# Cross attention: score maxima by two banks per reduction, values of two steps together

**Profiler page.** One profiled execution on the slowest core, in us unless ns is written; L12 is line 12 of the kernel. 1 busy time (PEld: TensorE's weight loads), 2 busy tenths in 40 slices (PEclk: granted clock), 3 DMA queues, 4 the chain that ended last, 5 costly groups with the idle time before them and its releaser, 6 DMA issues. The chain is left out here.

```text
span 1735.6 us, 29544 instructions
## 1 busy us (share of the span) xinstructions
PE 1531.3 (88%) x10917; PEld 833.4 (48%) x10941; DVE 1122.9 (65%) x2533; ACT 917.8 (53%) x1996; POOL 556.7 (32%) x692
## 2 busy tenths in 40 slices
PE   1667676599999999999999999699999998899998
PEld 1344343244444444444444544466666766544444
DVE  4745443487878787878878784556666655365554
ACT  1323233066677767677767767255555555343343
POOL 4010101121120303030303000578887788143331
PEclk9988887599999999999999999899999999799999
DMA  4222310803232323323222320000000000000001
GB/s 104 70 56 46 66 37 14 148 16 100 49 100 49 100 49 95 54 73 55 60 63 48 101 34 2 11 1 2 1 1 1 1 1 1 4 20 20 23 20 34
DMA packets 76978, 75.04 MB, mean 43 GB/s; under 512 B 12196, under 2 KB 66340, under 8 KB 75940
## 3 DMA queue, kind: packets, MB, share of 16 engines
q1 hardware_dynamic: 76836, 73.16, 19.1%
HBM read 42.47 MB, written 30.16 MB: 42 GB/s over the span
## 5 line engine op out<-in xcount | busy, mean ns | idle before, releaser
L1140 DVE TENSOR_REDUCE b_chunk_max<-psum 128x1 f32<-128x400 f32 (+1 forms) x1024 | 540.4, 570 | 161.4 <-PE psum L1346 154.2
L1275 ACT ACTIVATE b_prob<-psum 128x512 f32<-128x512 f32 (+1 forms) x832 | 450.4, 594 | 181.7 <-PE psum L1385 176.7
L1346 PE MATMUL psum<-k_stack,q_stack 128*128 128x400 bf16 (+1 forms) x1024 | 286.2, 343 | 21.0 <-DMA k_stack<-b_k_scratch 16.8
L1355 PE MATMUL psum<-b_prob,b_v_aug 128*32 128x256 f32 (+1 forms) x3328 | 265.8, 391 | 1.7 <-ACT b_prob L1275 0.4
L1385 PE MATMUL psum<-q_stack,k_stack 128*128 128x256 bf16 (+1 forms) x1664 | 253.8, 274 | 3.7 <-ACT b_prob L1275 3.3
L1385 PEld LDWEIGHTS psum<-q_stack,k_stack 128*128 128x128 bf16 (+1 forms) x1664 | 145.4, 99 | 122.8 <-ACT b_prob L1275 75.0
L1544 POOL TENSOR_SCALAR c_prob<-c_prob,c_rec 128x128 f32<-128x128 f32 (+1 forms) x256 | 192.5, 770 | 8.9 <-POOL c_kT L1553 8.3
L1959 DVE TENSOR_TENSOR e_hg<-e_gl,e_gate 128x512 f32<-128x512 f32 x124 | 123.4, 1018 | 88.3 <-PE psum L2007 83.9
L1627 DVE SCALAR_TENSOR_TENSOR c_turned<-psum,c_bias,c_tab 128x256 f32<-128x256 f32 x256 | 106.1, 476 | 112.0 <-PE psum L1760 112.0
L1662 ACT ACTIVATE c_prob<-psum,c_mneg 128x128 f32<-128x128 f32 (+1 forms) x256 | 104.3, 419 | 136.3 <-DVE c_mneg L1604 136.3
L1346 PEld LDWEIGHTS psum<-k_stack,q_stack 128*128 128x128 bf16 x1024 | 99.6, 98 | 131.9 <-DVE b_chunk_max L1140 97.4
(11 more groups left out here) (216 smaller groups left out, 1982.6 us busy)
## 6 DMA issues: line engine op xcount, KB each, us to landing
k_stack<-b_k_scratch SPq DMA_DIRECT2D x32, 600.4 KB, 10.2
b_k_scratch<-b_kparts SPq DMA_DIRECT2D x7, 1200.8 KB, 4.4
b_k_scratch<-b_kparts SPq DMA_DIRECT2D x7, 800.5 KB, 6.1
b_ctxT<-in_ctx SPq DMA_DIRECT2D x8, 600.4 KB, 11.9
e_w<-in_L_ffn_re_w SPq DMA_DIRECT2D x62, 64.0 KB, 1.9
a_scratch<-a_parts SPq DMA_DIRECT2D x16, 192.0 KB, 2.2
k_stack<-a_scratch SPq DMA_DIRECT2D x16, 192.0 KB, 4.7
q_stack<-b_q_scratch SPq DMA_DIRECT2D x32, 96.0 KB, 2.3
```

The source lines that it names most:

```text
L1140: nc.vector.tensor_reduce(out=chunk_max[:, half, q, column4(hh), c:c + 1], in_=max_bank(v)[:, 0:w], axis=AX.X, op=ALU.max).then_inc(max_do ...
L1275: nc.scalar.activation(prob[0:k, buf, par * 2 * T:(par + 1) * 2 * T], st_bank(v, par)[0:k, :], ACT.Exp, scale=HD ** -0.5).then_inc(exp_don ...
L1346: nc.tensor.matmul(max_bank(T_.now("unit"))[:, 0:hi - lo], queries_of(qst, h, slice(q * P, q * P + P)), keys_of(kst, h, slice(lo, hi)), st ...
L1355: last = nc.tensor.matmul(pv[32 * hh:32 * hh + 32, :], v_aug[0:k, kt, g * GH + hh, :], prob[0:k, buf, c:c + T], start=(kt == 0), stop=(kt ...
```

**Old kernel.**

| what | us |
|---|---|
| median of 3 runs | 1735.83 |
| span of the profiled execution | 1735.6 |
| TensorE / VectorE / ScalarE busy in the span | 1531.3 / 1122.9 / 917.8 |
| stretch 400 to 1060 us, cross attention: TensorE busy | 637.70 of 660 |
| same stretch: VectorE / ScalarE busy | 527.84 / 469.57 |
| same stretch: granted TensorE clock | 1.00 |
| units (L1346), busy in the stretch, x912 | 247.1 |
| values (L1355), x2972 | 237.5 |
| scores (L1385), x1486 | 226.3 |

**Reference program.**

```python
q = x @ Wq + bq;  k, v = jnp.split(y @ Wkv + bkv, 2, axis=-1)   # 16 heads of 8
attn = jnp.einsum('bhqd,bhkd->bhqk', q, k) * 8 ** -0.5          # (8, 16, 256, 1601)
attn = jax.nn.softmax(attn, axis=-1)
out = jnp.einsum('bhqk,bhkd->bhqd', attn, v)
out = out.transpose(0, 2, 1, 3).reshape(8, 256, 128) @ Wo + bo
```

**Patch.** A unit is now two products, each of 401 context rows in a PSUM bank of its own, and VectorE reduces both banks with one instruction; a group has 16 units, with two pairs of banks. The scores have two banks, one for each half. There are four buffers of exponentials, and the values of two steps are multiplied together, in even steps; in step 0 come those of the last step of the group before. The first unit of a step stands between the two halves of the scores.

```diff
-UNITS_B = QT * GH * 4
+PAIRS, PW = 2, 401
+PAIR_STARTS = [(0, 400), (800, 1200)]
+UNITS_B = QT * GH * PAIRS
-HEAD = 21
+HEAD = 11
+PBUFS = 4
+
+def values_of_step(n):
+
+    if n == 0:
+        return [KT - 1]
+    return [n - 2, n - 1] if n % 2 == 0 else []
...
-        MAX_BANKS, ST_BANKS = (2, 3, 4), (5, 6, 7)
+        def max_banks(n):
+            return psum[:, 2 + 2 * ((n - 1) % 2):4 + 2 * ((n - 1) % 2), 0:PW]
+
+        def st_bank(par):
+            return psum[:, 6 + par, :]
...
-                nc.vector.tensor_reduce(out=chunk_max[:, half, q, column4(hh), c:c + 1], in_=max_bank(v)[:, 0:w],
+                nc.vector.tensor_reduce(out=chunk_max[:, half, q, column4(hh), 2 * pair:2 * pair + 2], in_=max_banks(v),
                                         axis=AX.X, op=ALU.max).then_inc(max_done, 1)
...
-                    wait(act, pv_done, T_.now("step", 2))
-                    k, buf = tile_rows(n), (v - 1) % 2
+                    wait(act, pv_done, T_.now("step", PBUFS))
+                    k, buf = tile_rows(n), (v - 1) % PBUFS
...
-                wait(pe, max_done, T_.now("unit", 3))
+                wait(pe, max_done, T_.now("unit", 2))
...
+                for k, lo in enumerate(PAIR_STARTS[pair]):
+                    last = nc.tensor.matmul(max_bank(T_.now("unit"), k), queries_of(qst, h, slice(q * P, q * P + P)),
+                                            keys_of(kst, h, slice(lo, lo + PW)), start=True, stop=True)
+                last.then_inc(max_full, 1)
...
-                        wait(pe, exp_done, 2 * step - 1 + par - 3)
+                    def scores(par):
+                        wait(pe, exp_done, 2 * step - 1 + par - 2)
...
+                    scores(0)
                     for u in units[:1]:
...
                         unit(unit_group, u)
-                    if n == 1 and not first:
+                    scores(1)
+                    if n == 2 and not first:
 
                         pe.wait_ge(pv_copied, T_.now("group", -1))
...
-                    for u in units[1:2]:
-                        unit(unit_group, u)
+                    for kt in values_of_step(n):
+                        if pending:
+                            values(1 if n == 0 else n - kt)
+                    pending.append((g, n, (step - 1) % PBUFS))
                     it = prep_item(r, n, first, last)
                     if it:
                         item(*it)
-                    if pending:
-                        values()
-                    pending.append((g, n, buf, 1))
-                    for u in units[2:]:
+                    for u in units[1:]:
                         unit(unit_group, u)
```

More of the change, by code:

```diff
@@ L910, in cross_attention @@
         mparts = sb("b_mparts", [GH, 2, T], BF16)
-        prob = sb("b_prob", [P, 2, GH * T])
+        prob = sb("b_prob", [P, PBUFS, GH * T])
         pvs = sb("b_pvs", [P, T])
@@ L919, in cross_attention, with max_bank @@
         prep, pv = psum[:, 0, :], psum[:, 1, 0:T]
-        MAX_BANKS, ST_BANKS = (2, 3, 4), (5, 6, 7)
[L922 to L926, removed]
+        def max_bank(n, k):
+            return psum[:, 2 + 2 * ((n - 1) % 2) + k, 0:PW]
+        def max_banks(n):
+            return psum[:, 2 + 2 * ((n - 1) % 2):4 + 2 * ((n - 1) % 2), 0:PW]
+        def st_bank(par):
+            return psum[:, 6 + par, :]
         w_loaded, ones_set, half_stacked = pre.w_loaded, sem("b_ones_set"), sem("b_half_stacked")
@@ L1135, in unit @@
                 v = T_.up("unit")
-                q, c, hh = u // (4 * GH), u // GH % 4, u % GH
+                q, pair, hh = u // (PAIRS * GH), u // GH % PAIRS, u % GH
                 half = (T_.n["unit"] - 1) // UNITS_B % 2
-                w = CHUNKS[c][1] - CHUNKS[c][0]
                 dve.wait_ge(max_full, v)
-                nc.vector.tensor_reduce(out=chunk_max[:, half, q, column4(hh), c:c + 1], in_=max_bank(v)[:, 0:w],
+                nc.vector.tensor_reduce(out=chunk_max[:, half, q, column4(hh), 2 * pair:2 * pair + 2], in_=max_banks(v),
                                         axis=AX.X, op=ALU.max).then_inc(max_done, 1)
@@ L1270, in part @@
                     v = T_.up("step")
-                    wait(act, pv_done, T_.now("step", 2))
-                    k, buf = tile_rows(n), (v - 1) % 2
+                    wait(act, pv_done, T_.now("step", PBUFS))
+                    k, buf = tile_rows(n), (v - 1) % PBUFS
                     for par in range(2):
                         act.wait_ge(st_full, 2 * v - 1 + par)
-                        nc.scalar.activation(prob[0:k, buf, par * 2 * T:(par + 1) * 2 * T], st_bank(v, par)[0:k, :],
+                        nc.scalar.activation(prob[0:k, buf, par * 2 * T:(par + 1) * 2 * T], st_bank(par)[0:k, :],
                                              ACT.Exp, scale=HD ** -0.5).then_inc(exp_done, 1)
@@ L1341, in unit, with values @@
                 T_.up("unit")
-                wait(pe, max_done, T_.now("unit", 3))
-                q, c, hh = u // (4 * GH), u // GH % 4, u % GH
-                lo, hi = CHUNKS[c]
+                wait(pe, max_done, T_.now("unit", 2))
+                q, pair, hh = u // (PAIRS * GH), u // GH % PAIRS, u % GH
                 h = g * GH + hh
[L1346 to L1350, removed]
+                for k, lo in enumerate(PAIR_STARTS[pair]):
+                    last = nc.tensor.matmul(max_bank(T_.now("unit"), k), queries_of(qst, h, slice(q * P, q * P + P)),
+                                            keys_of(kst, h, slice(lo, lo + PW)), start=True, stop=True)
+                last.then_inc(max_full, 1)
+            def values(back):
+                g, kt, buf = pending.pop(0)
                 pe.wait_ge(exp_done, 2 * T_.now("step", back))
@@ L1379, in part @@
                     step = T_.now("step")
-                    k, buf = tile_rows(n), (step - 1) % 2
-                    for par in range(2):
-                        wait(pe, exp_done, 2 * step - 1 + par - 3)
+                    k = tile_rows(n)
+                    def scores(par):
+                        wait(pe, exp_done, 2 * step - 1 + par - 2)
                         for hh in (par, par + 2):
                             h = g * GH + hh
[L1385 to L1388, removed]
+                            last = nc.tensor.matmul(st_bank(par)[0:k, (hh // 2) * T:(hh // 2) * T + T],
+                                                    keys_of(kst, h, slice(n * P, n * P + k)),
+                                                    queries_of(qst, h, slice(0, T)), start=True, stop=True)
+                        last.then_inc(st_full, 1)
                     units = units_of_step(n) if units_left(r, n, last) else []
+                    unit_group = (g + 1) % 4 if n < M_STEP else (g + 2) % 4
+                    scores(0)
                     for u in units[:1]:
-                        unit_group = (g + 1) % 4 if n < M_STEP else (g + 2) % 4
                         if u == 0 and unit_group % 2 == 0:
@@ L1395, in part @@
                         unit(unit_group, u)
-                    if n == 1 and not first:
+                    scores(1)
+                    if n == 2 and not first:
                         pe.wait_ge(pv_copied, T_.now("group", -1))
-                    if n == 1 and r == 3:
+                    if n == 2 and r == 3:
                         pe.wait_ge(v_placed, T_.up("placed", 2 if first else 1))
-                    if n == 1 and r == 1:
+                    if n == 2 and r == 1:
                         pe.wait_ge(v_placed, T_.now("placed"))
-                    for u in units[1:2]:
-                        unit(unit_group, u)
+                    for kt in values_of_step(n):
+                        if pending:
+                            values(1 if n == 0 else n - kt)
+                    pending.append((g, n, (step - 1) % PBUFS))
                     it = prep_item(r, n, first, last)
@@ L1418, in _ @@
             parts_of_program(pe, T_, prologue, part)
-            pending[0] = pending[0][:3] + (0,)
-            values()
+            values(0)
             for it in (("pv", 3), ("attnT", 0), ("out", 0)):
```

**Outcome.** New time over old: 1.0101, so slower.

The changed kernel takes 1754.12 us (1753.51 to 1755.14), beside 1735.74 for the kernel before, each the median of four executions; the ratio is 1.0101, 95% interval 1.0087 to 1.0115. It is about 18 us slower.

A forecast was written before the change was run, and what follows sets the result against it. The prediction took TensorE, busy 637.7 of 660 us where the change acts, as the bound. Its sum was 1735.8 - 48 - 3 + 34 + 12 = 1731; it predicted 1730 us, 8 times in 10 between 1695 and 1765.

The forecast's parts named there:

- TensorE's path outside the two priced waits: Where the change acts, only TensorE's own time or new waits count; waits priced: score banks 34 us, maxima 12 us.
- Turns between full-array products and narrow ones: Values of two steps back to back save one turn, 0.25 us, six times in each of 32 groups: 48 us less.
- Waits for the two score banks: TensorE waits about 0.3 us for exponentials in 14 odd steps of each of 8 batches: 34 us more.
- Wait for the maxima at step 9: Transposes of the negated maxima wait 0.4 us more for the last reduction, 32 times: 12 us more.
- One reduction of two banks shortens the prologue: In the prologue, one reduction takes about 1.0 us instead of twice 570 ns: about 3 us less.

**Why the prediction was wrong.**

The forecast was 1730 us, 1695 to 1765, more likely faster than slower; measured are 1754 us against 1736, 18 slower. The time lies in the range, the direction is wrong. The sum was 48 us saved on turns and 3 in the prologue, against 34 us of waits for score banks and 12 for the maxima.

Two words for what follows. An item is a piece of preparation of the next batch, or of output, that TensorE does between the products of a step. A part is the time of one group, from one copy of its sums to the next; a batch has parts 0 to 3, part 0 holds the items that make the next batch's keys and queries, and in part 1, at step 9, a unit first needs the keys of the next batch.

- **The step that failed: that TensorE's path outside the two priced waits would stay as it was.** The forecast had no term for the keys, though the diff moves each item from ahead of the values to behind them, and the profile before already showed TensorE waiting 4.3 us for the keys in the stretch from 400 to 1060 us. **The longer wait for the keys is the main cause of the measured loss, some 11 of the 18 us:** with the reload of the keys cut short, the changed kernel took 1738.65 us instead of 1754.12, 15.5 us less, and the kernel before, cut in the same way, only 5 us less (1733.42 beside 1738.49). In the traces the same cut takes 14.5 us from part 1 of the changed kernel and 3.5 from that of the kernel before. The move of the item starts the transpose of the next x, from which the reload follows, 6.3 us ahead of the end of the group instead of 8.1; the reload is issued 1.3 us later, TensorE waits for it in seven groups and 13.7 us instead of four and 4.3, and behind the three longest waits its clock falls to 0.50. With the item put back ahead of the values 5.7 us of key waits are left and the clock does not fall; with the item alone moved behind them in the kernel before, there are 12.3 us of key waits and it takes 1743.4 us; with the values alone paired there, the key waits are 4.5 us.
- **Turns between full-array products and narrow ones, 48 us saved.** The size of one holds: the values of two steps take 1.01 us and one gap of 0.10, instead of 1.34. At 0.23 to 0.24 each, 192 times, that is 44 to 46 us. That it could be booked as a gain beside two waits is the second step that failed. With the values paired and nothing else changed, three banks each kept, the kernel took 1733.9 us, 3 less than before, since the bursts of scores and units then wait for banks. With the two banks each of the change and the reload cut short, pairs of values took 1738.65 us and single ones 1729.81: there the pairs cost some 9 us.
- **Waits for the two score banks, 34 us.** The mechanism is right and the size near: a wait of 0.36 us from start to start in an odd step without a second product. Over the seven full batches such waits come to 42 us in 105 places in TensorE's starts, against 4.5 us in 8 before; the forecast had 14 places a batch, and there are 15.
- **Wait for the maxima at step 9, 12 us more.** Right in kind: the scores ahead of the transposes now take 1.00 us to the next product, of which 0.78 is a wait (a trace with the last unit in an earlier step shows 0.22 in all), against 0.37 before (0.70 less 0.33). The difference of 0.41 was forecast as 0.4. In part 1 the key wait hides most of it.
- **One reduction of two banks shortens the prologue, 3 us.** Wrong, and it is a misreading of durations. The forecast set 1.0 us against twice 570 ns. Back to back, the reductions of the prologue start every 0.482 us before (32 from 328.8 to 343.8) and every 0.966 us after (16 from 331.3 to 345.8), so a pair costs two singles, and from the first reduction to the first copy of sums it is 44.3 us in both. The rows by tile, each engine's line with durations min/median/max and first and last start, before:

```profile
L1140 DVE TENSOR_REDUCE b_chunk_max<-psum x32: 559/561/575, 328.8 to 343.8; 128x1 f32<-128x400 f32 x24, 128x1 f32<-128x401 f32 x8
```

and after:

```profile
L1153 DVE TENSOR_REDUCE b_chunk_max<-psum x16: 981/988/993, 331.3 to 345.8; 128x2 f32<-128x802 f32 x16
```

- **The rest.** The last three groups of the program, the last of which has no units, took 60.6 us instead of 54.9; the forecast had no term for them either. Over half of that, 3.2 us, is there also with only the item moved.

The account by parts, after less before over seven batches, is -7.5, +14.5, +6.2 and -0.7 for parts 0 to 3 and +5.7 for the last three groups: 18.2 us between the first copy of the sums and the last. (The two profiled executions differ by 16.9 us as a whole; +2.5 lies ahead of the first unit and -3.8 behind the last copy, where the diff changes nothing.) Without part 1 it is 3.7: the 44 to 46 us of turns, and what the item gains in parts 0 and 3 by standing behind the values, are spent on banks and maxima.

The loss does not divide into shares that can be undone one by one. Putting the item back is no cure: the kernel then took 1749.0 us, as part 1 lost its 14.6 us but the same item waits again in parts 0 and 3, 10 us. So the forecast would have missed without the moved item too: that kernel, with key waits near those of before, is still 13 us slower than before, where the sum had 5 us faster. In its trace, over the seven full batches, 168 saved turns are worth some 39 us, while from start to start the waits for the score banks are 38 us longer than before and those for the maxima 9; the last three groups are 5.5 longer, and the prologue gives nothing. What part of the bank waits belongs to the two score banks and what to the coarser pairs for the maxima was not separated; filling the odd steps with a second pair turned part of the one wait into the other (0.36 us for scores into 0.47 us for a unit) and ended at 1746.2 us. Nor was it tried to move the items of x and q alone ahead of the values.

The Trainium skill, TensorEngine Tiling (Array Packing), "PSUM Bottleneck", says that tiling speeds TensorE but not the emptying of PSUM, which may become the limit. Both kernels tile their values alike, so no run here sets tiled products against untiled ones. What the runs show is akin to it: two steps' narrow products became 0.23 us shorter, and with two banks each the waits for the engines that empty them grew by more than that, with three by nearly as much.

**What to carry to other kernels.**

Grouping a kind of product to save turns between kinds also bunches everything between the groups; count for each consumer how long a burst its banks can hold, before the saving is booked. When a diff moves an instruction within a step, follow the longest chain that starts at it, through DMA, to the next wait that the profile already shows. Price an instruction of a busy engine by the distance of its starts back to back, not by its recorded duration.

**What the runs showed of the hardware that was not expected.**

- A max-reduction of 2 x 401 elements from two banks takes no less than two of 400 or 401: 0.966 us against 2 x 0.482, start to start, though the records last 0.988 and 0.561.
- The granted clock fell to 0.50 behind single waits of TensorE of 2.65 to 2.81 us in an otherwise full stretch, each time for some 3 us at half clock, by estimate 5 us of full clock in the three places. With the item put back and waits of at most 1.6 us it did not fall in that stretch. The length of a wait alone does not tell: in the other traces it fell behind waits of 1.81, 1.85, 2.21 and 2.34 us, and not behind others of 2.46, 2.47, 2.52 and 2.77.
- One execution out of ten of the kernel before with only the item moved took 7151 us instead of 1743, with matmuls of 400 columns at 1382 ns on average instead of 343 (the kernel before); its VectorE busy time was as ever (1126.8 us), and its granted clock is recorded as 1.00. No run tells why.
